# Two plain float32 tiles instead of four in the second and third layer of a graph network

## The edit

In the second and third layer the plain tiles are 2 and 9 in place of 2, 6, 10 and 14; tiles 6, 10 and 14 are now split, and tile 9 no longer is. The first layer keeps its five. Of the four high parts that VectorE makes in each of these layers, the one of unit 18 (tile 9, now plain) is replaced by that of unit 16. The row sums, laid before evenly over 30 units of the second and 25 of the third layer, are now 14 over units 4 to 31 of the second and 18 over units 4 to 30 of the third.

```diff
-NATIVE = ((1, 4, 7, 10, 13), (2, 6, 10, 14), (2, 6, 10, 14))
+NATIVE = ((1, 4, 7, 10, 13), (2, 9), (2, 9))
...
-HI_DVE_UNITS = tuple(layer * UL + since for layer in (1, 2) for since in (3, 11, 18, 27))
+HI_DVE_UNITS = tuple(layer * UL + since for layer in (1, 2) for since in (3, 11, 16, 27))
...
-SUM_SPANS = ((1, 2, 32), (2, 4, 29))
-SUM_AT = [u for layer, first, end in SUM_SPANS for u in range(layer * UL + first, layer * UL + end)]
-SUMMED_BY = {u: DEG_UNITS * (i + 1) // len(SUM_AT) for i, u in enumerate(SUM_AT)}
+
+SUM_SPANS = ((1, 4, 32, 0, 14), (2, 4, 31, 14, DEG_UNITS))
+SUMMED_BY = {layer * UL + u: done + (upto - done) * (u - first + 1) // (end - first)
+             for layer, first, end, done, upto in SUM_SPANS for u in range(first, end)}
```

## What the kernel has to compute

```python
adj_norm = _normalize_adj(adj)          # dinv[i] * adj[i, j] * dinv[j], dinv = (row sum + 1e-6) ** -0.5
h = _gcn(x, adj_norm, W1, b1, relu) + x # act(einsum('bij,bjf->bif', adj_norm, x) @ W + b)
h = _gcn(h, adj_norm, W2, b2, relu) + h
h = _gcn(h, adj_norm, W3, b3, None) + h
# then attention over the same adjacency matrix:
# h = x @ W_w.T + W_b; e = (h @ A) @ h.T; e += e.T; masked softmax over axis 1, times adj, times h, gate
```

## The kernel as it stood

| quantity | value |
|---|---|
| time, median of 3 (lowest to highest) | 2284.97 us (2284.93 to 2286.39) |
| the profiled execution: its time, its span | 2283.87 us, 2282.0 us |
| TensorE (PE) busy | 2151.1 us, 94% |
| VectorE (DVE) busy | 1825.0 us, 80% |
| ScalarE (ACT) busy | 1593.2 us, 70% |
| GpSimd (POOL) busy | 591.1 us, 26% |
| granted TensorE clock, share of full speed | 0.997 |
| chain that ended last: PE, DVE | 79%, 14% |

### One profiled run, no edit

One profiled execution on the slowest core, in us unless ns is written; L12 is line 12 of the kernel. 1 busy time (PEld: TensorE's weight loads), 2 busy tenths in 40 slices (PEclk: granted clock), 3 DMA queues, 4 the chain that ended last, 5 costly groups with the idle time before them and its releaser, 6 DMA issues.

```text
span 2282.0 us, 26053 instructions
## 1 busy us (share of the span) xinstructions
PE 2151.1 (94%) x8296; PEld 1449.8 (64%) x8296; DVE 1825.0 (80%) x2719; ACT 1593.2 (70%) x2495; POOL 591.1 (26%) x217
## 2 busy tenths in 40 slices
PE   0699999999999999999999999999999999999997
PEld 0477666766577755776657766677656766577754
DVE  5777879878898788987888878987779878898754
ACT  3687775877758777686757867587775877755474
POOL 0001460015500164011720127101470015500164
PEclk9999999999999999999999999999999999999999
DMA  9243476435845377453765428553475435830001
GB/s 263 88 147 123 108 168 153 160 130 130 174 129 174 105 159 172 136 176 97 162 148 161 161 76 194 128 185 123 106 168 152 159 129 131 176 81 1 35 14 43
DMA packets 357719, 303.81 MB, mean 133 GB/s; under 512 B 25680, under 2 KB 316624, under 8 KB 357584
## 3 DMA queue, kind: packets, MB, share of 16 engines
q1 hardware_dynamic: 334608, 285.37, 46.7%
q10 hardware_dynamic: 22976, 16.79, 3.0%
HBM read 276.89 MB, written 25.17 MB: 132 GB/s over the span
## 4 chain that ended last, share of the span: by engine, by line
PE 79%; DVE 14%; DMA 2%; issue 2%; POOL 1%; ACT 1%; SPq 1%; DVEq 0%; POOLq 0%; ACTq 0%
PE ps_z L992 17%; PE ps_z L880 14%; PE ps_z L887 10%; PE ps_z L889 10%; PE ps_z L891 9%; PE ps_e L976 4%; PE ps_e L978 4%; PE ps_e L980 4%; DVE a_lo L683 4%; DVE ps_e L703 2%; PE ps_e L902 2%; DMA first<-in_adj_dram 2%; DVE prob L814 2%; DVE feat L707 1%; PE ps_z L951 1%
## 5 line engine op out<-in xcount | busy, mean ns | idle before, releaser
L683 DVE TENSOR_TENSOR a_lo<-adj_t,a_hi 128x1024 fp32r<-128x1024 f32 x560 | 679.9, 1234 | 103.9 <-ACT a_hi L480 101.0
L480 ACT ACTIVATE a_hi<-adj_t 128x1024 fp32r<-128x1024 f32 x496 | 514.5, 1052 | 177.3 <-PE ps_z L891 176.1
L1026 POOL TENSOR_TENSOR prob<-prob,adj_t 128x2048 f32<-128x2048 f32 (+1 forms) x128 | 478.9, 3742 | 257.6 <-ACT prob L590 257.6
L992 PE MATMUL ps_z<-prob,h_norm 128*128 128x512 f32 x1024 | 459.6, 593 | 11.6 <-issue 10.4
L887 PE MATMUL ps_z<-a_hi,xs_lo 128*128 128x512 f32 x1120 | 411.3, 448 | 17.1 <-ACT gathered L496 8.4
L880 PE MATMUL ps_z<-adj_t,xs_full 128*128 128x512 f32 x832 | 381.6, 592 | 0.0
L889 PE MATMUL ps_z<-a_hi,xs_hi 128*128 128x512 f32 x1120 | 349.0, 393 | 0.0
L1015 POOL TENSOR_TENSOR feat<-feat,bias 128x512 f32<-128x512 f32 x32 | 66.5, 2077 | 1081.0 <-DVE xs_lo L668 1081.0
L891 PE MATMUL ps_z<-a_lo,xs_hi 128*128 128x512 f32 x1120 | 345.8, 390 | 0.0
L992 PEld LDWEIGHTS ps_z<-prob,h_norm 128*128 128x128 f32 x1024 | 192.9, 189 | 215.5 <-issue 206.1
L630 DVE STREAM_TRANSPOSE adj_t<-stage 128x1024 f32<-128x1024 f32 x224 | 269.5, 1228 | 20.1 <-POOL prob L1026 13.7
(11 more groups left out here) (88 smaller groups left out, 2139.2 us busy)
## 6 DMA issues: line engine op xcount, KB each, us to landing
deg_rows<-in_adj_dram SPq DMA_DIRECT2D x224, 512.0 KB, 4.5
stage<-in_adj_dram SPq DMA_DIRECT2D x896, 128.0 KB, 3.3
first<-in_adj_dram SPq DMA_DIRECT2D x32, 256.0 KB, 14.9
first<-in_adj_dram ACTq DMA_DIRECT2D x32, 256.0 KB, 13.0
x_dram<-feat SPq DMA_DIRECT2D x32, 256.0 KB, 2.4
feat<-in_x_dram SPq DMA_DIRECT2D x60, 128.0 KB, 3.8
h_dram<-h_rows SPq DMA_DIRECT2D x40, 192.0 KB, 2.2
h_in<-h_dram ACTq DMA_DIRECT2D x120, 64.0 KB, 3.3
```

What stands on the lines that cost most here:

```text
L480: nc.scalar.activation(a_hi[BUFFER[u]][:], half_columns(t, h), ACT.Copy).then_inc(s_hi_act, 1)
L683: nc.vector.tensor_tensor(a_lo[BUFFER[u]][:], half_columns(t, h), a_hi[BUFFER[u]][:].bitcast(F32), ALU.subtract).then_inc(s_lo, 1)
L992: last = nc.tensor.matmul(ps_z[g], h_norm[t % 2][:], natural(prob[t % RINGC][:], g), start=t == 0, stop=t == T - 1)
L1026: nc.gpsimd.tensor_tensor(r, r, adj_t[:, t, cols], ALU.mult).then_inc(s_prob, 1)
```

## A guess before measuring

TensorE, busy almost without a gap, was taken as the bound, with VectorE nearly as full up to unit 17. Gains of 1.46 us a graph in the second layer, none in the third, 12 us for eight graphs: 2273; predicted 2274, range 2264 to 2283.

## Timing with the edit

New time over old: 0.997, so close to no change.

The changed kernel takes 2278.28 us (median; 2276.40 to 2279.97) against 2285.38 us before (2283.12 to 2286.39), measured beside it: a ratio of 0.997 with a 95% interval of 0.9959 to 0.9981. It is faster by 7.1 us, 0.3%; forecast were 11 us. The profiled execution took 2278.20 us, its span is 2276.4 us.

The account below looks back on a forecast made before the run.

Parts of the forecast that it names:

- TensorE's saving: Second and third layer: three plain tiles become split, one split becomes plain; net 1.46 us a layer if nothing holds TensorE.
- VectorE keeps up in the second layer: Second layer, unit 17: VectorE's low part ends at 975.7, TensorE begins at 976.2; no wait, margin 0.5 us.
- VectorE late by 1.5 us at unit 17 of the third layer: Third layer, unit 17: low part ends at 1028.3, TensorE wants it at 1026.85; the wait eats the layer's whole gain.
- 2.8 us of new work: VectorE up to unit 17: two more low parts at 1.13 us and two more small feature operations at about 0.3 us.
- ScalarE ahead of VectorE: ScalarE gets four more high parts a layer but works units ahead, helped by fewer second-layer row sums; nothing added.
- The high part that VectorE makes for unit 16 in place of unit 18: VectorE's queue up to unit 17: the moved high part still lies within that stretch; no time of its own given.

## Afterwards

### Why the prediction had the right direction and too large a gain

**The main cause.** The kernel got faster by 7.1 us because TensorE works off a split tile in 2.72 us and a plain float32 tile in 3.45 us, and two plain tiles fewer in the second layer shortened that layer by 1.54 us in each of eight graphs. In the third layer the same tiles saved TensorE as much, but VectorE, whose queue there has no idle time, could not deliver two more low parts by unit 17 in time: that layer became 0.65 us longer. 8 x (1.54 - 0.65) = 7.1 us. With the change in the second layer alone the kernel took 2276.4 us, with it in the third layer alone 2288.3, before 2285.4, so the part in the third layer is better left out.

**TensorE's saving, foretold as 1.46 us a layer: right.** The second layer showed 1.54 us.

**VectorE keeps up in the second layer, foretold with 0.5 us to spare: right.** Its low part of unit 17 was done about 0.6 us before TensorE began the unit, and TensorE's rows show no wait there.

**VectorE late by 1.5 us at unit 17 of the third layer, so that its whole gain is lost and nothing more: the mechanism right, the size too small.** This is the step that failed. TensorE began unit 17 2.2 us later than without a wait, and 2.2 less the gain of 1.54 is the 0.65 us by which the layer got longer. Two terms were missing from the 1.5:
- The third layer starts worse than before, by 0.39 us. TensorE's last units of the second layer, the right half of tile 14, became shorter, but VectorE's chain of epilogues (what it does with the weight products before the next layer's low parts) starts from weight products that come ahead of them. TensorE reaches unit 3 of the third layer 0.39 us sooner and waits 0.39 us longer for its low part. With the change in the second layer alone the third layer, its own tiles as before, still took 50.55 us in place of 50.19.
- Handing over costs something each time. The forecast let TensorE begin at the instant at which a low part was done; the rows show it 0.13 to 0.22 us behind the point at which VectorE goes on to its next operation where a wait is shown, and 0.30 us at unit 17 (1026.07 against 1025.77).

1.5 + 0.39 + 0.3 is 2.2 us. TensorE's starts give the same: 0.39 us lost at unit 3, 0.2 at units 10 and 11, 1.65 at units 13 to 17, which took 8.45 us in place of 6.80.

**That the 1.5 us was not further off was luck.** It was worked out from a low part of unit 17 that ended at 1025.5 in the kernel before, with 2.8 us of new work on top, and from TensorE wanting it at 1026.85. That low part ended at 1026.7: it took 2.32 us in place of 1.22, beside GpSimd's last bias addition (1024.02 to 1025.64). From the right figure VectorE would have come 2.7 us late, the third layer 1.2 us longer and the total about 2283 us. It did not, because in the changed kernel that addition began within the low part (1024.86, the low part 1024.63 to 1025.85) and was held itself.

**Why the third layer has no slack.** The forecast saw that VectorE has no idle time there, and did not name the cause. It is GpSimd. Its bias additions, in the third layer only, made two of VectorE's small feature operations take 1.39 us in place of 0.34, before the change as behind it. With these additions cut to 4 of 128 features (the others get no bias) the third layer took 48.99 us in place of 50.84, and the kernel 2267.2 us: 1.20 of the 1.54 us that the tiles save came through in that layer too.

The Trainium skill, "SBUF — State Buffer", section "Who interferes with whom", states that a VectorE instruction with two inputs in SBUF (the on-chip memory in which the tiles and features lie) contends with a GpSimd instruction that reads SBUF, and calls it an exclusive lock. The trace agrees: the feature operation that began at 1011.55, inside GpSimd's addition of 1010.64 to 1012.79, ended at 1012.94, 0.15 us behind it, while four small operations of VectorE that read one of their large inputs from PSUM, the memory that TensorE writes, took their usual 1.13 us from 997.78 on, beside the addition of 996.88 to 999.03.

**ScalarE ahead of VectorE, so that its work and the row sums add nothing: nearly right.** It was not what held units 14 to 17, since easing GpSimd's part alone took those waits away. But with the sums laid as before (17 and 15 in the two layers, in place of 14 and 18) the third layer took 51.08 us in place of 50.84, since ScalarE's last high parts before the layer's end delayed VectorE's chain of epilogues. The new laying carries about 1.7 us of the gain.

**The high part that VectorE makes for unit 16 in place of unit 18, foretold to stay within the stretch that counts: right.** With VectorE making that of unit 20 in its place, behind unit 17, the third layer was 0.59 us shorter, the 0.60 us that the operation costs VectorE. The total did not show it (2278.2 us), because TensorE ran at half its clock for 3.4 us in more of the attention stages.

### What to carry to other kernels

When one engine hands work to another unit by unit, count both queues up to the unit where the slack is smallest, layer by layer; the same edit gained 1.54 us in the layer with slack and lost 0.65 us in the layer without. Look for what anchors the second engine's chain: a saving behind that anchor only becomes a longer wait. And where an operation takes several times its usual time at a fixed place, ask which other engine works beside it before taking work out of the queue: thinning GpSimd's additions gave 11 us, more than the whole change. (That kernel leaves out most of the bias, so the 11 us are what the additions cost where they stand, not a gain that is there to take.)

### What the runs showed of the hardware

- GpSimd and VectorE held each other up in both directions. VectorE's feature operation took 1.39 us beside a bias addition and 0.34 without, and an addition that began while VectorE ran four low parts back to back took 5.55 us, where the other three of the layer took 2.15. Whatever its length, a full addition ended 1.16 us behind the operation or run of operations of VectorE in which it had begun: the one of 5.55 us at 1030.41, behind low parts that ended at 1029.25; one of 2.15 at 1012.79, behind a low part that ended at 1011.63; before the change one of 1.62 at 1025.64, behind a high part that ended at 1024.48.
- An addition 32 times smaller (16 elements a partition in place of 512) still took GpSimd 1.06 us, from 1007.03 to 1008.09, and VectorE's operations beside it showed no delay. It had begun 0.23 us behind the start of a low part and ended 0.07 us behind its end (1008.02). So most of the 1.06 us may be waiting for that low part; no run here shows such an addition without one beside it.
- TensorE's granted clock fell to half for 3.4 us in some of the attention stages and not in others of the same execution, each time just behind a wait of 1.8 us; such a stage took 107.5 us in place of 106.2. It happened in one of seven stages before and after the change, in four of seven with the high part moved, in three with the change in the third layer alone and with the thin additions, in two with the change in the second layer alone, and in none with the old row sums. That is enough to hide a gain of 4.7 us in the total. Stage times between fixed marks showed what the total did not.
